# The first layer's weights in two transfers, the output projection's part issued earlier

## The chip, the cores and the metric

The kernel runs on eight NeuronCores of one Trainium2 chip, each with its own share of the work and no exchange between them. The metric is the device time in microseconds of the slowest core. Names used below: TensorE (PE) does matmuls, VectorE (DVE), ScalarE (ACT) and GpSimd (POOL) the elementwise work, and SyncE (SP) issues all the transfers (DMA) between the chip's memory and the cores' on-chip memory.

## What is computed

The input x is 4 x 512 x 128. Each token is normalised, then two branches are computed from the result and both are added to x.

```
xn  = layernorm(x)
out = x + causal_attention(xn)            # 8 heads of 16, with a rank-one bias per head
        + local_transformer(xn)           # 2 layers, below

layer(x): h = shift_token(x)
          q, k, v = split(h @ wqkv)       # 8 heads of 64; q, k scaled to norm 1, rotary
          o = attention over windows of 64 tokens and the window before
          x = x + o @ wo                  # the output projection, 512 -> 128
          h = layernorm(shift_token(x)) * lg + lb
          a, g = split(h @ w1 + b1)       # 128 -> 2 x 341
          x = x + (a * gelu(g)) @ w2 + b2 # 341 -> 128
```

## The kernel before

Each core computes 320 tokens of one sequence, with the tokens ahead of them that they need. All of it is held in on-chip memory. The local transformer's tokens are worked on in three tiles per layer (tiles 0 to 2 for the first layer, 3 to 5 for the second). From the output projection on, the 320 tokens are two chunks: chunk 0 is 192 tokens, chunk 1 is 128.

The order of the work is written out by hand, as a list of steps in the text `ORDER`. Every engine walks the same list and does its own part of each step, in that order; engines wait for one another by semaphores only. So a step such as `wo 0 0` (output projection, layer 0, chunk 0) is four matmuls on PE and two additions on VectorE, and `load 13` is a transfer issued by SyncE and nothing on the other engines. Steps that are named below:

- `load k`: SyncE issues one input transfer. Load 13 is the first layer's weights `lay[:, 0, :]`, load 14 the second layer's, load 15 the float constants `cf`, load 16 the second layer's query, key and value weights `Wf[:, 1, :]`, load 17 the last weights `tl`, load 18 the residual rows of x, in two transfers.
- `v n`: the values of tile n are copied from PSUM to `va` by ScalarE, and SyncE then copies half of them into `ve`, shifted by a window. SyncE waits for the copy first, so what stands behind `v n` in the list is issued after it.
- `split w`: SyncE moves pieces of the causal attention's queries or keys into the stacks `stq` and `stk`. `mmax g k` are the matmuls on these stacks whose row maxima are taken.
- `wo l j`, `centre l j`, `mlp l j c`, `w2 l j`: output projection, centring for the layer norm (with the constants `cf`), and the two halves of the MLP.
- `pv n s`, `wT n a`: attention output and the transpose of the softmax weights of tile n.

One row of `lay` holds, per partition and layer, the 512 columns of the output projection's weights, then 682 of `w1`, then 384 of `w2`: 1578 columns of four bytes. They come with one transfer and one semaphore, `s_lay[0]`. PE waits for it in `wo 0 0` and in `wo 0 1` (L1462), and again in each `mlp` step:

```
N_LAYER = NP * D + 2 * HID + NCH * D
Wo = lay[:, :, 0:NP * D].rearrange("p l (c n) -> p l c n", c=NP)
W1 = lay[:, :, NP * D:NP * D + 2 * HID]
W2 = lay[:, :, NP * D + 2 * HID:N_LAYER].rearrange("p l (c n) -> p l c n", c=NCH)
```

PE runs a few matmuls on zeros into an unused accumulator where it would otherwise stand (`ZEROS`); these are the rows with `acc<-zero` in the trace.

Of the kernel before, what the change touches and what calls it, by code (L numbers as in the profile page):

```python
# [27 lines left out]
B, T, D = 4, 512, 128  # L28
# [17 lines left out]
NP = FH // 2  # L46
# [163 lines left out]
mask 0 0@6, add 1 1/D, add 1 0, mask 0 1@2, ropeT 0 1@0, log 1, split 1, newton 1, max 0 0, mask 1 0@5, qkv 2 1@1,  # L210
v 1, score 0, mask 1 1@0, exp 0 0, max 0 1, norm 1 0, qkv 2 2@4, norm 1 1, add 2 1, rope 2 1, ropeT 1 0@6,
ropeT 1 1@1, norm 2 0, norm 2 1, rope 2 0, log 2, sums 2, exp 0 1, add 2 0/D, mask 2 0@3, score 1, newton 2,
max 1 0, mask 2 1@6, max 1 1, weights 0 0, v 2, mmax 0 0@1, load 18, mmax 0 1@2, ropeT 2 0/D@4, weights 1 0,
exp 1 0, ropeT 2 1/D@1, load 13, mmax 0 2@5, tables 1 0, load 15, weights 1 1/D, mmax 0 3@2, exp 1 1, wT 0 0@4,
max 2 0, score 2, tables 1 1, max 2 1, wT 1 0@1, neg 1, wT 1 1@0, mmax 0 4@5, pv 0 0/D@4, pv 1 0/D@2, exp 2 0,
weights 2 0, mmax 0 5@1, mmax 0 6@0, weights 2 1, mmax 1 0@5, wo 0 0@4, exp 2 1, wT 2 0@3, mmax 1 1@2, load 16,
mmax 1 2@1, centre 0 0/D@6, wT 2 1@0, tables 1 2, mmax 1 3@5, var 0 0@4, mmax 1 4@3, pv 2 0@2, rstd 0 0@1,
# [106 lines left out]
def build(nc, x_first, x_rest, x_rows, Wqkv, wqkv, in_first, in_after, rope, layers, tail, consts, masks, stack_rows, out):  # L324
# [31 lines left out]
    with ExitStack() as ctx:  # L356
# [3 lines left out]
        def sem(name):  # L360
            return ctx.enter_context(nc.semaphore(name))
# [25 lines left out]
        lay = sb("lay", [P, DEPTH, N_LAYER])  # L387
# [72 lines left out]
        s_after = sem("next_in")  # L460
        s_rope_rest = sem("rope_rest_in")
        s_wf = [sem(f"win_qkv_in{w}") for w in range(3)]
        s_lay = [sem(f"layer_weights_in{l}") for l in range(DEPTH)]
        s_wf1 = sem("win_qkv_in_next")
        s_tail = sem("main_out_weights_in")
# [352 lines left out]
        @block.sync  # L818
        def _(sp):
            def load(sp, k):  # L820

                if k == 0:
                    sp.dma_start(xi[:, :, :], x_first).then_inc(s_x[0], 16)
                elif k == 1:
                    sp.dma_start(xtok[:, :, :], x_rest).then_inc(s_x[1], 16)
                elif k < 5:
                    w = k - 2
                    sp.dma_start(Wf[:, 0, INNER * w:INNER * (w + 1)], wqkv[0, :, INNER * w:INNER * (w + 1)])\
                        .then_inc(s_wf[w], 16)
                elif k == 5:  # L830
                    sp.dma_start(first[:, :], in_first).then_inc(s_first, 16)
                elif k == 6:
                    sp.dma_start(rp[:, :, :, :, :], rope).then_inc(s_rope_rest, 16)
                elif k == 8:
                    sp.dma_start(after[:, :], in_after).then_inc(s_after, 16)
                elif k == 9:
                    sp.dma_start(Wm[:, :], Wqkv).then_inc(s_main, 16)
                elif k == 11:
                    sp.dma_start(cb[:, :, :].bitcast(U16), masks).then_inc(s_masks, 16)
                elif k == 12:  # L840
                    sp.dma_start(stk[KPAD:KM, :, :].bitcast(U16), stack_rows[0:KM - KPAD]).then_inc(s_rows_in, 16)
                    sp.dma_start(stq[KPAD:KMAX, :, :].bitcast(U16), stack_rows[KM - KPAD:, :, 0:OWN]).then_inc(s_rows_in, 16)
                elif k < 15:
                    l = k - 13
                    sp.dma_start(lay[:, l, :], layers[l]).then_inc(s_lay[l], 16)
                elif k == 15:
                    sp.dma_start(cf[:, :, :], consts).then_inc(s_consts, 16)
                elif k == 16:
                    sp.dma_start(Wf[:, 1, :], wqkv[1]).then_inc(s_wf1, 16)
                elif k == 17:  # L850
                    sp.dma_start(tl[:, :, :], tail).then_inc(s_tail, 16)
                else:
                    assert k == 18
                    for j in range(NCK):
                        sp.dma_start(xres[0:CHUNKS[j][2], slots(j), :], rows_of(x_rows, j)).then_inc(s_xr, 16)  # L855

            def stacks(w, p, sem_, n):

                sp.wait_ge(sem_, n)
                for r_, term in enumerate(TERMS):  # L860
                    if term[w] == p:
                        sp.dma_start((stq, stk)[w][MD * r_:MD * (r_ + 1), :, :], part[:, w, p, cols(w)])\
                            .then_inc(s_stk, 16)

            for st in steps:
                kind = st[0]

                if kind == "mqkv" and st[1] < 2:
                    stacks(st[1], 0, *ready("part0", st[1]))
                elif kind == "split":  # L870
                    w = st[1]
                    stacks(w, 1, s_p1, w + 1)
                    stacks(w, 2, s_p2, w + 1)
                elif kind == "load":
                    load(sp, st[1])
                elif kind == "mmaxT":

                    sp.wait_ge(s_mmT, 1)
                    for i in range(2):
                        sp.dma_start(stq[KMAX:KM, :, P * i:P * i + P], mmT[N_MAX * i:N_MAX * (i + 1), :])\  # L880
                            .then_inc(s_mst, 16)
                    for a in range(2):
                        sp.dma_start(stq[KMAX:KM, a:MH:2, 2 * P:OWN],
                                     mmT[2 * N_MAX:3 * N_MAX:2, WIN * a:WIN * a + WIN]).then_inc(s_mst, 16)
                elif kind == "v":

                    n = st[1]
                    l, t = tile_of(n)
                    i = t - TILE0
                    sp.wait_ge(*ready("v", n))  # L890
                    if i:
                        if l:
                            sp.wait_ge(done["pv"], valued(n - NTW))
                        sp.dma_start(ve[0:WIN, i, :, :], va[0:WIN, i, :, :]).then_inc(s_ve[i], 16)
                    if i + 1 < NTW:
                        if l:
                            sp.wait_ge(done["pv"], valued(n - NTW + 1))
                        if not packed(n):
                            sp.dma_start(ve[WIN:P, i + 1, :, :], va[WIN:P, i, :, :]).then_inc(s_ve[i + 1], 16)
                        else:  # L900
                            for a in range(2):
                                sp.dma_start(ve[WIN:P, 1, FH // 2 * a:FH // 2 * (a + 1), :], vp[WIN * a:WIN * a + WIN, :, :])\
                                    .then_inc(s_ve[1], 16)
                elif kind == "out":
                    j = st[1]
                    sp.wait_ge(s_yo, j + 1)
                    sp.dma_start(rows_of(out, j), yo[0:CHUNKS[j][2], slots(j), :]).then_inc(s_out, 16)
            sp.wait_ge(s_out, 16 * NCK)
# [394 lines left out]
        def _(pe):  # L1303
# [12 lines left out]
            for st in steps:  # L1316
# [27 lines left out]
                elif kind == "qkv":  # L1344
                    n = st[1]
                    l, t = tile_of(n)
# [46 lines left out]
                elif kind == "score":  # L1393

                    n = st[1]
                    l, t = tile_of(n)
# [30 lines left out]
                elif kind == "pv":  # L1427
                    n = st[1]
                    l, t = tile_of(n)
# [25 lines left out]
                elif kind == "wo":  # L1455
                    _, l, j = st
                    o = bank(st)[:, 0:width(j)]
                    for m in range(NTW):
                        if chunk_of(m) <= j:
                            for s in values_of(NTW * l + m):  # L1460
                                pe.wait_ge(*ready("pv", NTW * l + m, s))
                    pe.wait_ge(s_lay[l], 16)  # L1462
                    for c in range(NP):
                        i = mm(o, Wo[:, l, c, :], oT[:, c, chunk(j)], c == 0, c == NP - 1)
                    i.then_inc(done[kind], 1)
# [209 lines left out]
```

## Time and profile before

| | us |
|---|---|
| time before, median of 3 runs | 94.84 (94.34 to 95.09) |
| the profiled execution | 94.93 |
| its span on the slowest core (core 1) | 93.1 |
| spans of cores 0 to 7 | 91.5, 93.1, 92.4, 91.6, 92.2, 91.3, 92.5, 92.4 |
| PE busy on core 1 | 86.6 (93%) |
| DVE, ACT, POOL busy on core 1 | 75.6 (81%), 56.7 (61%), 33.7 (36%) |
| DMA, its share of the chain that ended last | 13% |

The span is the time from a core's first to its last instruction; the profiled execution's own time is 1.83 us more than the longest span. The granted clock of TensorE is 1.0 on all eight cores. Times in a timeline are microseconds from the span's start. For a transfer the profile has the time at which SyncE issued it and the time from the issue to the landing, and for an engine's idle time what ended it.

### The profile page before, as it was taken

The numbers are of one execution on the slowest core, as the hardware profiler recorded it, in microseconds if no ns is written. First come the engines' busy times: TensorE is split into PE (matmuls) and PEld (weight loads), VectorE is DVE, ScalarE is ACT, GpSimd is POOL, SyncE is SP. The second block draws the span as 40 slices with busy tenths as digits, with TensorE's granted clock in tenths as the row PEclk, the third lists the DMA queues.
The fourth block names the chain that finished last, engine by engine and source line by source line (L and its number), as shares of the span: only waits on it lengthen the run. The fifth ranks groups of instructions, "written<-read, shape, count | busy, mean of one in ns | idle before, by whom it ended". The sixth has DMA issues, their size and how long they took to land.

```text
span 93.1 us, 2542 instructions; the slowest of 8 cores (91.3 to 93.1 us)
## 1 busy us (share of the span) xinstructions
PE 86.6 (93%) x871; PEld 60.4 (65%) x871; DVE 75.6 (81%) x187; ACT 56.7 (61%) x176; POOL 33.7 (36%) x44
## 2 busy tenths in 40 slices
PE   5979999999999995999997999999999999999990
PEld 2326354543555883877976865667679677999980
DVE  0268999999989999496578799999999999944751
ACT  5004458478489496156521898999999892508520
POOL 4221007948949435702020228185642400032000
PEclk9999999999999999999999999999999999999999
DMA  1889605993654689400000002860004200000002
GB/s 48 97 242 314 227 6 144 173 115 70 144 86 112 87 198 314 163 0 7 0 0 0 3 11 67 189 260 0 11 0 83 71 0 0 0 7 0 0 0 70
DMA packets 5436, 7.73 MB, mean 83 GB/s; under 512 B 731, under 2 KB 4203, under 8 KB 5419
## 3 DMA queue, kind: packets, MB, share of 16 engines
q1 hardware_dynamic: 5424, 7.58, 34.4%
q8 instruction: 7, 0.11, 0.6%
q14 instruction: 5, 0.04, 0.2%
HBM read 5.07 MB, written 0.16 MB: 56 GB/s over the span
## 4 chain that ended last, share of the span: by engine, by line
PE 60%; DMA 13%; DVE 11%; ACT 5%; issue 4%; POOL 2%; SPq 2%; DVEq 0%; POOLq 0%; ACTq 0%
PE ps L1305 47%; DMA lay<-in_layers 9%; PE acc L1305 5%; DVE turns L1181 5%; DMA xtok<-in_x_rest 4%; PE ps L1425 3%; PE ps L1379 3%; DVE ss L1149 3%; POOL turns L671 2%; ACT L965 1%; SPq L855 1%; ACT sq L1014 1%; PE ps L1326 1%; ACT gl L1045 1%; ACT pw L1030 1%
## 5 line engine op out<-in xcount | busy, mean ns | idle before, releaser
L1305 PE MATMUL ps<-Wf,xs 128*64 128x128 f32 (+1 forms) x60 | 16.5, 432 | 0.6 <-DVE xs L1263 0.6
L671 POOL TENSOR_TENSOR turns<-turns,rn 128x512 f32<-128x512 f32 (+1 forms) x10 | 10.5, 1061 | 14.6 <-DVE rn L1167 14.4
L1030 ACT ACTIVATE pw<-ps,wmx 128x128 f32<-128x128 f32 (+1 forms) x40 | 13.9, 378 | 0.5 <-DVE wmx L1207 0.4
L1305 PE MATMUL acc<-zero 128*128 128x512 bf16 x36 | 11.3, 441 | 1.0 <-DVE zero L1064 1.0
L1181 DVE TENSOR_TENSOR turns<-ps,rt 128x1024 f32<-128x1024 f32 (+1 forms) x10 | 11.3, 1162 | 0.0
L1305 PE MATMUL ps<-cb 128*128 128x128 bf16 (+5 forms) x72 | 11.1, 258 | 0.0
L1014 ACT ACTIVATE sq<-ps 128x512 f32<-128x512 f32 (+1 forms) x11 | 6.2, 574 | 5.1 <-PE ps L1305 5.1
L662 POOL TENSOR_TENSOR turns<-turns 128x512 f32<-128x512 f32 x6 | 7.6, 1273 | 4.6 <-DVE turns L1181 4.6
L949 POOL TENSOR_TENSOR rl<-vl,mhalf 128x2 f32<-128x2 f32 (+1 forms) x4 | 2.5, 629 | 18.1 <-DVE vl L1233 18.1
L1305 PEld LDWEIGHTS ps<-Wf,xs 128*64 128x64 f32 (+1 forms) x60 | 6.4, 161 | 4.1 <-issue 3.5
L1030 ACT ACTIVATION_READ_ACCUMULATOR pw<-ps,wmx 128x1 f32 x40 | 8.9, 223 | 0.0
L1274 DVE TENSOR_REDUCE mmx<-ps 128x1 f32<-128x448 f32 (+2 forms) x14 | 8.7, 638 | 0.0
L632 ACT ACTIVATE pT<-ps 128x512 f32<-128x512 f32 x8 | 4.6, 605 | 5.9 <-PE ps L1425 5.7
L1305 PE MATMUL ps<-hc,lay 128*128 128x192 f32 (+3 forms) x48 | 7.7, 305 | 0.0
L1305 PEld LDWEIGHTS acc<-zero 128*128 128x128 bf16 x36 | 3.7, 111 | 6.0 <-issue 3.8
L1053 ACT ACTIVATE pm<-ps 128x512 f32<-128x512 f32 (+1 forms) x16 | 7.5, 570 | 0.0
L1252 DVE SCALAR_TENSOR_TENSOR gl<-ps,first,gl 128x192 f32<-128x192 f32 (+3 forms) x12 | 4.6, 382 | 2.9 <-ACT gl L1045 2.5
L1305 PEld LDWEIGHTS ps<-cb 128*128 128x128 bf16 (+2 forms) x72 | 5.4, 101 | 2.3 <-issue 2.0
L1149 DVE TENSOR_REDUCE ss<-sq 128x8 f32<-128x512 f32 (+1 forms) x11 | 6.7, 650 | 0.0
L740 POOL TENSOR_TENSOR pw<-pw,wrec 128x512 f32<-128x512 f32 (+1 forms) x6 | 5.8, 968 | 2.6 <-DVE wrec L1214 2.6
L1379 PE MATMUL ps<-xi,turns 128*128 128x128 f32 x42 | 6.5, 279 | 0.2 <-POOL turns L671 0.2
L1207 DVE TENSOR_REDUCE wmx<-ps 128x4 f32<-128x512 f32 (+2 forms) x12 | 6.4, 571 | 0.3 <-PE ps L1305 0.2
(132 smaller groups left out, 187.8 us busy)
## 6 DMA issues: line engine op xcount, KB each, us to landing
lay<-in_layers SPq DMA_DIRECT2D x2, 789.0 KB, 6.3
ve<-va SPq DMA_DIRECT2D x7, 128.0 KB, 2.4
Wf<-in_wqkv SPq DMA_DIRECT2D x3, 256.0 KB, 6.0
stk<-part SPq DMA_DIRECT2D x6, 128.0 KB, 3.9
Wf<-in_wqkv SPq DMA_DIRECT2D x1, 768.0 KB, 10.1
stq<-part SPq DMA_DIRECT2D x6, 80.0 KB, 3.2
after<-in_after SPq DMA_DIRECT2D x1, 224.0 KB, 7.4
cb<-in_masks SPq DMA_DIRECT2D x1, 224.0 KB, 7.1
```

What stands on the lines that cost most here:

```text
L662: eng.tensor_tensor(cos, cos, sin[:, :, ::-1, :], ALU.add)\
L671: eng.tensor_tensor(qk[:, b, hs, :], qk[:, b, hs, :], rn[:, b, hs].rearrange("p (h a) -> p h a", a=1).to_broadcast([P, hs.stop - hs.start, ...
L740: eng.tensor_tensor(at, at, wrec[:, b, blocks(a)].rearrange("p (c a) -> p c a", a=1).to_broadcast([P, NP, k]), ALU.mult).then_inc(made_by( ...
L1014: act.activation(sq[:, n % 2, hs, :], bank(st)[:, 0:FD * (hs.stop - hs.start)] .rearrange("p (h d) -> p h d", d=FD), ACT.Square)\
L1030: act.activation(at, src[:, keys_of(n) * c:keys_of(n) * (c + 1)], ACT.Exp, bias=wmx[:, b, k:k + 1], accum_out=wsum[:, b, k:k + 1]).then_in ...
L1053: act.activation(pm[:, k, 0:exp_width(k)], bank(st)[:, 0:exp_width(k)], ACT.Exp).then_inc(s_pm, 1)
L1149: dve.tensor_reduce(ss[:, b, hs], sq[:, b, hs, :], AX.X, ALU.add).then_inc(s_ss, 1)
L1181: dve.tensor_tensor(turns[:, b, :, hs, :], raw.rearrange("p (k h d) -> p k h d", k=1, d=FD).to_broadcast([P, 2, many, FD]), rope_table(n, ...
L1207: dve.tensor_reduce(wmx[:, b, k:k + e], src, AX.X, ALU.max, negate=True).then_inc(s_wmx, 1)
L1274: dve.tensor_reduce(mmx[:, to:to + n], src, AX.X, ALU.max, negate=True).then_inc(s_mmx, 1)
L1305: return pe.matmul(o, a, b, start=start, stop=stop)
L1379: i = pe.transpose(o[:, P * c:P * c + P], qk[:, n % 2, h:h + 2, :].rearrange("p h d -> p (h d)"), identf)
```

## The change

Load 13 is split. Its first 512 columns, the output projection's weights, get a semaphore of their own and are issued ahead of step `v 2`, that is, before SyncE waits for the third tile's values. The other 1066 columns become load 19, which is issued right behind the residual rows of x (load 18), and keep the old semaphore. PE's output projection of the first layer waits for the new semaphore, its MLP for the old one. No arithmetic is changed.

```diff
-max 1 0, mask 2 1@6, max 1 1, weights 0 0, v 2, mmax 0 0@1, load 18, mmax 0 1@2, ropeT 2 0/D@4, weights 1 0,
-exp 1 0, ropeT 2 1/D@1, load 13, mmax 0 2@5, tables 1 0, load 15, weights 1 1/D, mmax 0 3@2, exp 1 1, wT 0 0@4,
+max 1 0, mask 2 1@6, max 1 1, weights 0 0, load 13, v 2, mmax 0 0@1, load 18, load 19, mmax 0 1@2, ropeT 2 0/D@4, weights 1 0,
+exp 1 0, ropeT 2 1/D@1, mmax 0 2@5, tables 1 0, load 15, weights 1 1/D, mmax 0 3@2, exp 1 1, wT 0 0@4,
...
+        s_wo0 = sem("first_output_weights_in")
         s_lay = [sem(f"layer_weights_in{l}") for l in range(DEPTH)]
...
-                elif k < 15:
-                    l = k - 13
-                    sp.dma_start(lay[:, l, :], layers[l]).then_inc(s_lay[l], 16)
+                elif k == 13:
+                    sp.dma_start(lay[:, 0, 0:NP * D], layers[0, :, 0:NP * D]).then_inc(s_wo0, 16)
+                elif k == 14:
+                    sp.dma_start(lay[:, 1, :], layers[1]).then_inc(s_lay[1], 16)
+                elif k == 19:
+                    sp.dma_start(lay[:, 0, NP * D:], layers[0, :, NP * D:]).then_inc(s_lay[0], 16)
...
-                    pe.wait_ge(s_lay[l], 16)
+                    pe.wait_ge(s_lay[l] if l else s_wo0, 16)
```

SyncE's queue between the last stack pieces (`stk<-part`) and the second layer's weights, before the change. `ve<-va` are the copies of the values, `xres` the residual rows, and the row of 1578 columns is load 13:

```order
L862 DMA stk<-part 16x8x512 [waits main_part2]
L894 DMA ve<-va 64x512 [waits v_A]
L899 DMA ve<-va 64x512
L894 DMA ve<-va 64x512 [waits v_A]
L855 DMA xres<-in_x_rows 96x2x128
L855 DMA xres<-in_x_rows 128x128
L845 DMA lay<-in_layers 128x1578
L847 DMA cf<-in_consts 128x256
L849 DMA Wf<-in_wqkv 128x1536
```

The same stretch after it:

```order
L866 DMA stk<-part 16x8x512 [waits main_part2]
L898 DMA ve<-va 64x512 [waits v_A]
L903 DMA ve<-va 64x512
L845 DMA lay<-in_layers 128x512
L898 DMA ve<-va 64x512 [waits v_A]
L859 DMA xres<-in_x_rows 96x2x128
L859 DMA xres<-in_x_rows 128x128
L849 DMA lay<-in_layers 128x1066
L851 DMA cf<-in_consts 128x256
L853 DMA Wf<-in_wqkv 128x1536
```

The 512 columns now stand ahead of the second wait for values; the other 1066 stand where the whole load stood, and nothing else has moved.

PE before the change, at the output projection of chunk 0. The matmuls with `lay` are `wo 0 0`, those ahead of them belong to `mmax 1 0`, those behind to `wT 2 0`; in brackets stand the semaphores that an instruction waits for:

```order
L1305 MATMUL ps<-stk,stq 128x448 [waits stack_rows_in,masks_in,main_stacks_in,main_max]
L1305 MATMUL ps<-cb 128x128
L1305 MATMUL ps<-oT,lay 128x192 [waits pv_D,layer_weights_in0]
L1305 MATMUL ps<-oT,lay 128x192 x3
L1425 MATMUL ps<-xi,pw 128x128 [waits wn_P,win_exp]
```

PE after it, the same place:

```order
L1309 MATMUL ps<-stk,stq 128x448 [waits stack_rows_in,masks_in,main_stacks_in,main_max]
L1309 MATMUL ps<-cb 128x128
L1309 MATMUL ps<-oT,lay 128x192 [waits pv_D,first_output_weights_in]
L1309 MATMUL ps<-oT,lay 128x192 x3
L1429 MATMUL ps<-xi,pw 128x128 [waits wn_P,win_exp]
```

Only the semaphore's name has changed in PE's row; the order of the instructions is the same on PE, VectorE, ScalarE and GpSimd.

## Rows read from the trace of the kernel before

**Rows 1.** The list of cores: span, and mean granted TensorE clock.

```profile
core 0: 91.5 us, clock 1.000
core 1: 93.1 us, clock 1.000
core 2: 92.4 us, clock 1.000
core 3: 91.6 us, clock 1.000
...
core 6: 92.5 us, clock 1.000
core 7: 92.4 us, clock 1.000
```

**Rows 2.** Core 1, the chain that ended last: start, duration, what.

```profile
29.18 7.92 DMA lay<-in_layers
```

**Rows 3.** Core 1, timeline of PE: start, duration, line, operation, idle before it.

```profile
35.97 0.22 PE L1305 MATMUL ps<-cb 128*128 128x128 bf16 x1
37.23 1.54 PE L1305 MATMUL ps<-oT,lay 128*128 128x192 f32 x8 [1.05 <-DMA lay<-in_layers]
...
39.70 0.56 PE L1305 MATMUL ps<-xa,cf 128*128 128x192 f32 x2
...
44.60 1.47 PE L1305 MATMUL ps<-hc,lay 128*128 128x192 f32 x8
```

**Rows 4.** Core 0, timeline of PE, the same place.

```profile
35.54 0.22 PE L1305 MATMUL ps<-cb 128*128 128x128 bf16 x1
35.67 1.54 PE L1305 MATMUL ps<-oT,lay 128*128 128x192 f32 x8
```

**Rows 5.** Core 2, timeline of PE, the same place.

```profile
36.21 0.22 PE L1305 MATMUL ps<-cb 128*128 128x128 bf16 x1
36.59 1.54 PE L1305 MATMUL ps<-oT,lay 128*128 128x192 f32 x8 [0.15 <-DMA lay<-in_layers]
```

**Rows 6.** Cores 6 and 7, timeline of PE, a row of each.

```profile
36.69 1.54 PE L1305 MATMUL ps<-oT,lay 128*128 128x192 f32 x8 [0.83 <-DMA lay<-in_layers]
...
36.46 1.54 PE L1305 MATMUL ps<-oT,lay 128*128 128x192 f32 x8 [0.45 <-DMA lay<-in_layers]
```

**Rows 7.** Core 1, timeline of SyncE's issues: start and duration of the issue.

```profile
24.52 0.58 SPq L899 DMA_DIRECT2D ve<-va  x1
27.53 0.46 SPq L894 DMA_DIRECT2D ve<-va  x1
...
29.18 0.43 SPq L845 DMA_DIRECT2D lay<-in_layers  x1
29.64 0.44 SPq L847 DMA_DIRECT2D cf<-in_consts  x1
```

**Rows 8.** Core 1, issues with KB and us to landing; last, the three first `Wf`.

```profile
tl<-in_tail SPq DMA_DIRECT2D x1, 192.0 KB, 2.6
...
cf<-in_consts SPq DMA_DIRECT2D x1, 128.0 KB, 7.8
...
DMA to landing us min/median/max: 5.3/6.0/7.1
```

**Rows 9.** Core 2, busy time by microsecond; at the end clock, DMA share, GB/s.

```profile
26.00:27.00 1.00, 1.00 (x30) 0.76 (x32) 0.94 (x4) 0.95 (x6) 0.00 (x0) 1.00 1.09 131
27.00:28.00 1.00, 0.79 (x19) 0.34 (x9) 0.76 (x2) 0.74 (x3) 0.73 (x1) 1.00 0.58 111
```

**Rows 10.** Core 2: SyncE's issues, the last `stk`'s landing, PE at `mmax 0 0`.

```profile
21.45 3.03 SPq L862 DMA_DIRECT2D stk<-part  x3
...
25.19 0.60 SPq L899 DMA_DIRECT2D ve<-va  x1
...
stk<-part SPq DMA_DIRECT2D x1, 128.0 KB, 3.8
...
27.77 0.35 PE L1305 MATMUL ps<-stk,stq 98*128 98x448 bf16 x1 [0.21 <-issue]
```

## The prediction

> **What bounds the kernel now.** I read five views in this order. First the list of cores [rows 1]: every core keeps the full granted clock, and the spans run up to 93.1 us. The time is that of the slowest core, here core 1; the profiled execution took 94.93 us, so 1.83 us lie around its span. Second, core 1's chain of work that ended last [rows 2]. It is almost all TensorE (PE, 93% busy), with one long transfer in the middle: the first layer's weights, issued at 29.18 us, carry the chain for 7.92 us.
>
> Third, PE's timeline around that transfer on core 1 [rows 3]. The last small matmul ahead of the output projection `wo 0 0` starts at 35.97 us. `wo 0 0` itself starts at 37.23, after 1.05 us of idle time that the weights' landing ends. Core 0 shows the same place without that wait [rows 4]: 35.54 and 35.67, so the projection follows 0.13 us after that matmul starts. Core 1 without the wait would start it at 35.97 + 0.13 = 36.10 us, which is 1.13 us earlier.
>
> Fourth, the same place on the other cores. Core 2 reaches it latest by its own work, 36.21 us [rows 5]. Without the wait it would start `wo 0 0` at 36.34 instead of 36.59, 0.25 us earlier. Cores 6 and 7 idle 0.83 and 0.45 us there [rows 6]. On cores 1 and 2 the shift (1.13, 0.25) was 0.08 and 0.10 more than the idle time (1.05, 0.15), so I add 0.09: 0.92 and 0.54 us. Core 4 waits too, and its span is shorter than theirs. Core 0 does not wait, and core 3 with 91.6 us is as early as core 0.
>
> Then the stretch from the start of `wo 0 0` to the end of the span, the tail. Core 1: 93.1 - 37.23 = 55.87 us. Core 0, which did not wait: 91.5 - 35.67 = 55.83. Core 2: 92.4 - 36.59 = 55.81. Core 6: 92.5 - 36.69 = 55.81. Core 7: 92.4 - 36.46 = 55.94 [rows 1, 3 to 6]. A core that waited and one that did not have the same tail within 0.2 us, so nothing behind the projection makes up for the wait, and what is saved there should reach the end whole.
>
> **The change, part by part.**
>
> *The output projection's weights go ahead.* They are 512 of 1578 columns, 256 of 789 KB. On core 1 SyncE issues the values' copy of the second tile at 24.52 us, and then stands until 27.53 for ScalarE's copy of the third tile's values [rows 7]. The new issue falls into that gap. An issue takes about 0.45 to 0.6 us there, and more than 2 us are free, so it costs nothing; were the gap not there, everything behind it on SyncE would come 0.5 us later, which matters only to the transfers weighed below.
>
> When does it land? Issued at about 25.15 us. The quick bound is the 192 KB tail load, alone on the queue, 2.6 us from issue to landing: 27.8 us. The slow bound is the three loads of the same 256 KB shape at the start, with a dozen others around them, 7.1 us at most: 32.3 us [rows 8]. Core 2 issues some 0.7 us later: 33.0. It is needed at 36.10 on core 1 and at 35.67 on core 0. Even by the slow bound over 2 us are left, so the wait is gone on every core. I take 3.5 us, between the two but near the quick bound, since the queue empties just then: on core 2 the engines' share falls from 1.09 to 0.58 in the microsecond after 27 us [rows 9].
>
> A rule of the Trainium skill (DMA: Bandwidth & Descriptors, Anatomy of one DMA) puts a transfer at about 2.0 us fixed plus its bytes over 436 GB/s. For 256 KB that estimate is 2.6 us, where the trace has 2.6 us for 192 KB, so they nearly agree. The same rule speaks against a split, which pays the fixed part twice. Here the second part's fixed time would run beside the first's, so by the rule too the sum stays.
>
> *The rest, 1066 columns or 533 KB,* is issued where the whole was, 29.18 us. Before, all 789 KB had landed by 37.1 us; with 256 KB fewer ahead it cannot reasonably be later. Its first reader is now `mlp 0 0 0`, which started at 44.60 [rows 3] and moves to 44.60 - 1.13 = 43.47. That is 6 us of cover; cost nothing.
>
> *The constants `cf`* are issued at 29.64 as before and landed 7.8 us later, at 37.44 [rows 7, 8]. `centre 0 0` reads them. It started at 39.70, 2.47 us behind `wo 0 0` [rows 3], and would move to 38.57. So 1.1 us are left if `cf` gains nothing. It should gain: 256 KB fewer stand before it.
>
> *The copy of the third tile's values* now stands behind 256 KB on the queue. It is issued at 27.53; by the slow bound of 7.1 us it lands at 34.6. Its reader is `pv 2 0`, which stands behind `centre 0 0` in the list and so is later than 38.57. Cost nothing. The residual x is read by the last additions alone.
>
> *The added semaphore* changes only what two matmul groups wait for. Nothing on VectorE, ScalarE or GpSimd moves in its order.
>
> *The sum.* New spans: core 1 93.1 - 1.13 = 91.97; core 2 92.4 - 0.25 = 92.15; core 7 92.4 - 0.54 = 91.86; core 6 92.5 - 0.92 = 91.58; core 4 no later than these; cores 0 and 3 unchanged, 91.5 and 91.6. The slowest becomes core 2, and the span goes from 93.1 to 92.15. So of core 1's 1.13 us only 0.95 count. 94.93 - 0.95 = 93.98 us. The median of the runs before, 94.84, is 0.09 below the profiled one; with the whole 0.95 that would give 93.89. I take 94.0, since another execution's slowest core need not be one that waits so long.
>
> **The rivals.**
>
> *A, little gain.* Which core is slowest, and whether that core waits, is settled anew in each execution. If the slowest is usually one that is late by its own first loads, as core 2 is, it gains what core 2 gains: 0.25 us, 94.84 - 0.25 = 94.6. For it: core 2 is only 0.7 us behind core 1. Against: cores 1, 6 and 7, three of the four longest spans, all idle at least 0.45 us, and core 0, among the shortest, never waits.
>
> *B, more gain.* In the executions that are not profiled the landing may be later than core 1's, or all cores start evenly as cores 0 and 3 do. With the whole 1.13 us counted: 93.7. With the slowest at core 3's 91.6 us: 94.84 - 1.5 = 93.3.
>
> *C, slower: the early weights hold up the main attention's stacks.* `mmax 0 0` waits for the last stack row's transfer `stk`. On core 2 SyncE ends its issues at 24.48, the last, issued at about 23.9, lands 3.8 us later, at 27.7, and `mmax 0 0` starts at 27.77 after idling 0.21 us [rows 10]. The new 256 KB are issued on core 2 at about 25.8, before that landing. At the 131 GB/s of the microsecond from 26 [rows 9] they take 2.0 us of the queue. If `stk` had to share all of it, `mmax 0 0` would be up to 2 us late, and the kernel would end at 93.98 + 2.0 = 96.0. It decides once the delay on core 2 passes 0.95 us. Against: the `stk` bytes are issued first, on the same queue, and the copies of values issued behind it, the last at 25.19, did not keep it from landing in 3.8 us. Half of that delay gives 95.0, no change.
>
> On one queue descriptors are started in order, says the Trainium skill (DMA: Bandwidth & Descriptors, Queues, rings and completion order). By that rule C would not happen at all; no row here shows two such transfers crossing.
>
> *D, the wait is only exchanged.* `cf` lands no earlier and late: it would take over from 37.44, and `centre 0 0` needs it at 38.57. It costs only beyond a further 1.1 us, and if it took the whole 0.95 us back the time would be 94.9. I put D at nearly nothing.
>
> **How the numbers follow.** My forecast, 93.98 within 0.4 (93.6 to 94.4): 50 in 100. A: 22. B: 14. C: 7. D and the half of C: 7. The predicted time is 94.0 us. The range runs from 93.4, which leaves out the far end of B, to 94.8, which takes in A and D and leaves C out. One per cent of 94.84 is 0.95 us, about what a measurement of this kernel tells from no change. The forecast sits right on that bound: faster by over 1% means below 93.89, which holds for B and for a little under half of the forecast's own spread, together 0.37; within 1% the rest of it with A and D, 0.57; slower by over 1%, above 95.79, is the larger part of C, 0.06.
>
> **What the profile after would show.** Right: the load of 512 columns is issued near 25 us on each core and lands by 30; no core idles for `lay` before `wo 0 0`, which starts by 36.4 us on all eight; the tail from there is 55.8 to 55.9 us; the slowest core ends near 92.2 us. Wrong: `mmax 0 0` idling more than 0.4 us or `stk` taking over 4.7 us to land (C), an idle time of PE before `centre 0 0` (D), or spans of the cores spread as before although the wait is gone (A).

## The result and the profile after

| | before | after |
|---|---|---|
| time, median (us) | 94.73 (94.04 to 95.32, 22 runs) | 94.14 (93.81 to 94.39, 22 runs) |
| ratio | | 0.9934, 95% interval 0.9919 to 0.995 |
| the profiled execution (us) | 94.93 | 93.91 |
| its slowest span (us) | 93.1 (core 1) | 92.1 (core 3) |
| PE busy on the slowest core | 86.6 (93%) | 87.1 (95%) |
| DMA, its share of the chain that ended last | 13% | 7% |

The changed kernel takes 0.59 us less, two thirds of a per cent, and the interval excludes no change. The two profiled executions differ by more, 1.02 us. Much of what follows is about that difference between one pair of executions and the medians. A few executions of the experiments below were in a slower state of the chip; the ratios leave them out, the medians do not.

The list of cores of the changed kernel, which answers to [rows 1]: span and granted clock.

```profile
core 0: 91.5 us, clock 1.000
core 1: 91.7 us, clock 1.000
core 2: 91.3 us, clock 1.000
core 3: 92.1 us, clock 1.000
core 4: 91.8 us, clock 1.000
core 5: 91.3 us, clock 1.000
core 6: 91.7 us, clock 0.997
core 7: 92.0 us, clock 0.998
```

Before, five cores lay above 92 us; now one does. The slowest is core 3, which was among the shortest before.

PE's timeline on core 3 of the changed kernel, which answers to [rows 3]: start, duration, engine, line, what it does, and in brackets any idle time ahead.

```profile
36.06 0.22 PE L1309 MATMUL ps<-cb 128*128 128x128 bf16 x1
36.19 1.54 PE L1309 MATMUL ps<-oT,lay 128*128 128x192 f32 x8
...
38.66 0.56 PE L1309 MATMUL ps<-xa,cf 128*128 128x192 f32 x2
...
43.56 1.47 PE L1309 MATMUL ps<-hc,lay 128*128 128x192 f32 x8
```

`wo 0 0` follows 0.13 us behind the last small matmul, with no idle time. `centre 0 0` (the row with `cf`) and the first MLP step (with `hc,lay`) have none either. SyncE's queue on the same core, which answers to [rows 7]:

```profile
24.59 0.59 SPq L903 DMA_DIRECT2D ve<-va  x1
25.23 0.58 SPq L845 DMA_DIRECT2D lay<-in_layers  x1
27.63 0.46 SPq L898 DMA_DIRECT2D ve<-va  x1
...
29.27 0.43 SPq L849 DMA_DIRECT2D lay<-in_layers  x1
29.74 0.43 SPq L851 DMA_DIRECT2D cf<-in_consts  x1
```

The new load (L845) goes into the gap ahead of the third tile's values. The view of the tile `lay` on core 3 gives its time from issue to landing. First the load of 512 columns (after the number of issues: how long the issue took in ns, and its start), then the rest:

```profile
L845 SPq DMA_DIRECT2D lay<-in_layers x1: 581/581/581, 25.2 to 25.2; - x1
...
DMA to landing us min/median/max: 3.4/3.4/3.4
```

```profile
L849 SPq DMA_DIRECT2D lay<-in_layers x1: 429/429/429, 29.3 to 29.3; - x1
...
DMA to landing us min/median/max: 6.0/6.0/6.0
```

The output projection's weights are there at 25.2 + 3.4 = 28.6 us and are needed at 36.19. On all eight cores the landing takes 3.4 us in this execution. The rest is there at 29.3 + 6.0 = 35.3 and is needed at 43.56.

The last transfer of the stack `stk`, which rival C is about, on core 1: issued at 23.0 us, landed 3.9 us later.

```profile
L866 SPq DMA_DIRECT2D stk<-part x1: 583/583/583, 23.0 to 23.0; - x1
...
DMA to landing us min/median/max: 3.9/3.9/3.9
```

What PE waited for on core 3, in total, times and longest:

```profile
PE acc L1309 <- DVE zero L1068: 1.0, 1, 1.0
PE ps L1309 <- DVE xs L1267: 0.6, 1, 0.6
PE ps L1309 <- ACT oT L633: 0.2, 1, 0.2
PE ps L1309 <- ACT xT L633: 0.2, 1, 0.2
PE ps L1383 <- POOL turns L672: 0.2, 1, 0.2
```

No DMA is in the list. The 7% of DMA that are left in the chain (the table above) are one load at its head, the constants `first`, of 6.31 us.

### The profile page after: what moved, and what is told of

It reads as the page before. It is cut to its first block, busy times and chain, and to the rows that moved or that the text cites. A ratio compares the mean times of both kernels' runs of the same rounds, so it can differ in the third digit from the quotient of the medians.

```text
span 92.1 us, 2543 instructions; the slowest of 8 cores (91.3 to 92.1 us)
## 1 busy us (share of the span) xinstructions
PE 87.1 (95%) x871; PEld 60.6 (66%) x871; DVE 75.7 (82%) x187; ACT 56.7 (62%) x176; POOL 33.7 (37%) x44
## 3 DMA queue, kind: packets, MB, share of 16 engines
q1 hardware_dynamic: 5568, 7.58, 35.2%
## 4 chain that ended last, share of the span: by engine, by line
PE 71%; DVE 7%; DMA 7%; ACT 4%; issue 4%; POOL 2%; SPq 1%; DVEq 0%; ACTq 0%; POOLq 0%
PE ps L1309 55%; DMA first<-in_first 7%; PE ps L1383 6%; PE acc L1309 5%; PE ps L1429 5%; DVE turns L1185 3%; POOL turns L672 2%; ACT L969 1%; DVE ss L1153 1%; ACT sq L1018 1%; ACT gl L1049 1%; ACT xT L633 1%; DVE turns L663 1%; PE ps L1489 1%; DVE xs L1267 1%
```

## The experiments

Three questions were open. Is the wait in `wo 0 0` all that the change removes, and does it need the split? Do bytes that are issued early hold up the stacks, as rival C had it? And why do the medians show less than the profiles? Each kernel is compared with runs of the kernel before on the same chip. Their median is 94.68 us for the early place, the split at the old place, the late transfer and the load ahead of the stacks; 94.56 for the zeros, the other order of the first loads and the first of the runs with fewer bytes behind; and 94.31 for the second of these and for both kernels once more.

### The whole transfer at the early place

The kernel before with load 13 moved as it is, 789 KB in one piece.

```diff
-max 1 0, mask 2 1@6, max 1 1, weights 0 0, v 2, mmax 0 0@1, load 18, mmax 0 1@2, ropeT 2 0/D@4, weights 1 0,
-exp 1 0, ropeT 2 1/D@1, load 13, mmax 0 2@5, tables 1 0, load 15, weights 1 1/D, mmax 0 3@2, exp 1 1, wT 0 0@4,
+max 1 0, mask 2 1@6, max 1 1, weights 0 0, load 13, v 2, mmax 0 0@1, load 18, mmax 0 1@2, ropeT 2 0/D@4, weights 1 0,
+exp 1 0, ropeT 2 1/D@1, mmax 0 2@5, tables 1 0, load 15, weights 1 1/D, mmax 0 3@2, exp 1 1, wT 0 0@4,
```

> Edit: the kernel before, with the whole load of the first layer's weights (789 KB, one transfer) issued ahead of step v 2, at about 25.1 us instead of 29.2. Theory 1 (the wait at the output projection is all there was to win, and any landing before about 35.4 us is early enough): the whole load takes 5 to 8 us from its issue, lands by 33 us, PE does not idle for it, and the time is that of the changed kernel, ratio 0.993 to the kernel before, between 0.990 and 0.997. Theory 2 (the split is needed, because 789 KB that early hold up what is issued behind them: the third tile's values for pv 2 0, the constants for centre 0 0): PE idles ahead of centre 0 0 or pv 2 0 and the ratio is 1.00 or more.

Measured: 93.98 us, ratio 0.9922 (0.9894 to 0.9951). Core 3, the view of the tile `lay` again:

```profile
L845 SPq DMA_DIRECT2D lay<-in_layers x1: 579/579/579, 25.2 to 25.2; - x1
...
DMA to landing us min/median/max: 8.3/8.3/8.3
```

It lands at 25.2 + 8.3 = 33.5 us, a little later than was expected, and 5.9 to 8.3 us after its issue over the cores. No core idles for it. The last `stk` transfer, with 789 KB right behind it on the queue, lands in 3.8 to 3.9 us, as in the kernel before and in the changed one. So the early place alone gives what the change gives, within the intervals, and bytes issued behind the stacks do not hold them up.

### The split at the old place

The changed kernel with both parts where the whole had been.

```diff
-max 1 0, mask 2 1@6, max 1 1, weights 0 0, load 13, v 2, mmax 0 0@1, load 18, load 19, mmax 0 1@2, ropeT 2 0/D@4, weights 1 0,
+max 1 0, mask 2 1@6, max 1 1, weights 0 0, v 2, mmax 0 0@1, load 18, load 13, load 19, mmax 0 1@2, ropeT 2 0/D@4, weights 1 0,
```

> Edit: the split alone. The 512 columns of the output projection are issued behind the residual rows, at about 29.2 us, the other 1066 columns directly behind them. Theory 1 (only the landing of what wo 0 0 reads counts): 256 KB at this place land 3.5 to 5 us after their issue, at 33 to 34 us, before PE is ready at 35.4 to 36.4 us. PE does not idle, and the ratio is that of the changed kernel, 0.993, between 0.990 and 0.997. Theory 2 (the place ahead of v 2 is what helps, the queue behind 29 us is too slow even for 256 KB): it lands after 36 us, and the ratio is between 0.997 and 1.00. That the queue is slow in the microseconds from 30 to 33 speaks for theory 2.

Measured: 94.17 us, ratio 0.9945 (0.9921 to 0.9969). The slowest landing of the first part is core 4's, here by the same view of the stretch around its issue:

```profile
L845 SPq DMA_DIRECT2D lay<-in_layers x1: 428/428/428, 29.1 to 29.1; - x1
...
DMA to landing us min/median/max: 6.1/6.1/6.1
```

29.1 + 6.1 = 35.2 us, and `wo 0 0` starts there at 36.03 without idle time. The landing takes 3.3 to 6.1 us over the cores, up to 1.1 us longer than was expected, yet no core waits. Within the intervals the split alone gives the gain as well. Either half of the change suffices: 256 KB land early enough from 29 us, and 789 KB from 25 us. Only 789 KB from 29 us do not.

### The whole transfer made late

The kernel before with another load of the same kind (`Wf`, load 16) ahead of load 13, which is issued later.

```diff
-exp 1 0, ropeT 2 1/D@1, load 13, mmax 0 2@5, tables 1 0, load 15, weights 1 1/D, mmax 0 3@2, exp 1 1, wT 0 0@4,
+exp 1 0, ropeT 2 1/D@1, load 16, mmax 0 2@5, tables 1 0, load 13, load 15, weights 1 1/D, mmax 0 3@2, exp 1 1, wT 0 0@4,
...
-weights 2 0, mmax 0 5@1, mmax 0 6@0, weights 2 1, mmax 1 0@5, wo 0 0@4, exp 2 1, wT 2 0@3, mmax 1 1@2, load 16,
+weights 2 0, mmax 0 5@1, mmax 0 6@0, weights 2 1, mmax 1 0@5, wo 0 0@4, exp 2 1, wT 2 0@3, mmax 1 1@2,
```

> Edit: the kernel before, with the second layer's 768 KB of query, key and value weights issued ahead of the first layer's weights, where those were; these follow. Theory 1 (one-for-one: a later landing moves wo 0 0 and everything behind it, with a tail of 55.8 to 55.9 us on every core): the weights land near 39.5 to 40.2 us, all eight cores idle 3 to 4 us at wo 0 0, the slowest span is about 40.2 + 55.9 = 96.1, the time about 97.6 to 98.2 us, ratio 1.030 to 1.036, and the cores' spans lie closer together than before, since the landing and not their own work sets them. Theory 2 (some of a delay is made up behind it): a tail under 55 us, ratio under 1.02.

Measured: 99.77 us, ratio 1.0514 (1.0454 to 1.0575), above what was expected. From the list of cores:

```profile
core 0: 93.6 us, clock 1.000
...
core 2: 97.0 us, clock 0.982
...
core 5: 92.8 us, clock 1.000
...
core 7: 97.6 us, clock 0.983
```

PE's timeline at `wo 0 0`, core 0 and then core 2:

```profile
37.76 1.54 PE L1305 MATMUL ps<-oT,lay 128*128 128x192 f32 x8 [1.71 <-DMA lay<-in_layers]
```

```profile
39.69 2.30 PE L1305 MATMUL ps<-oT,lay 128*128 128x192 f32 x8 [3.38 <-DMA lay<-in_layers]
```

The tail from there is 93.6 - 37.76 = 55.84 us on core 0, the same as before, and 97.0 - 39.69 = 57.31 on core 2, 1.5 us more. Core 2's windows of one microsecond show why. The columns are the window, then PE, PE's weight loads, VectorE, ScalarE and GpSimd with their instructions, then the granted clock, the DMA share and GB/s.

```profile
39.00:40.00 1.00, 0.31 (x2) 0.34 (x3) 0.00 (x0) 0.00 (x0) 0.12 (x1) 1.00 0.05 17
40.00:41.00 1.00, 1.00 (x6) 1.00 (x5) 0.00 (x0) 0.00 (x0) 0.00 (x0) 0.66 0.00 0
41.00:42.00 1.00, 1.00 (x5) 0.91 (x4) 0.00 (x0) 0.00 (x0) 0.00 (x0) 0.50 0.00 0
...
43.00:44.00 1.00, 1.00 (x6) 0.76 (x5) 0.63 (x2) 0.54 (x1) 0.00 (x0) 0.64 0.00 0
44.00:45.00 1.00, 1.00 (x12) 0.86 (x10) 0.84 (x3) 0.58 (x2) 0.00 (x0) 1.00 0.00 0
```

After 3.38 us of idle time the granted clock falls to 0.50, the level of 1.2 GHz. The eight matmuls of `wo 0 0` take 2.30 us instead of 1.54. The cores whose idle time was 1.65 and 1.71 us (5 and 0) keep the full clock and the tail of 55.8 to 55.9. The six that idled 2.77 to 3.83 us lose 1.3 to 1.5 us more each. So the wait is one-for-one as long as it is short; a longer one costs the clock on top. The expectation had left this out.

### Late, but with PE kept busy

The same late transfer, with 16 matmuls on zeros ahead of `wo 0 0`.

```diff
-ZEROS = {("qkv", 0, 0): 3, ("qkv", 0, 1): 2, ("mqkv", 0): 5, ("qkv", 2, 2): 3, ("ropeT", 1, 0): 1, ("ropeT", 1, 1): 2,
+ZEROS = {("wo", 0, 0): 16, ("qkv", 0, 0): 3, ("qkv", 0, 1): 2, ("mqkv", 0): 5, ("qkv", 2, 2): 3, ("ropeT", 1, 0): 1, ("ropeT", 1, 1): 2,
```

> Edit: the kernel whole_late (first layer's weights behind the second layer's 768 KB), with 16 matmuls on zeros ahead of PE's wait at wo 0 0 (16 x 0.213 = 3.4 us), so that PE works while it has to wait. In whole_late the cores that idled 2.8 to 3.8 us came back at a granted clock of 0.5 for about 3 us and had a tail of 57.2 to 57.4 us, and the two that idled 1.7 us stayed at 1.0 with 55.8 to 55.9. Theory 1 (the extra 1.4 us are the clock, and the idle time before brought it down): the granted clock stays at 1.0, the tail is 55.8 to 56.0 on every core, the cores whose weights land late end 1.3 us sooner than in whole_late, the time is 97.7 to 98.5 us, ratio 1.032 to 1.041, and cores whose weights land by 37.7 lose up to 1.7 us by the filling. Theory 2 (the extra tail is contention or a step behind that is late with the constants cf): the tail stays at 57.2 us or more.

Measured: 97.29 us, ratio 1.0285 (1.0232 to 1.0338), against 1.0514 without the zeros on another chip. Core 1, PE's timeline:

```profile
36.13 3.61 PE L1305 MATMUL acc<-zero 128*128 128x512 bf16 x16
39.67 1.54 PE L1305 MATMUL ps<-oT,lay 128*128 128x192 f32 x8
```

And its window behind that, with the columns as above:

```profile
40.00:41.00 1.00, 1.00 (x8) 1.00 (x7) 0.00 (x0) 0.00 (x0) 0.00 (x0) 1.00 0.00 0
```

The projection starts as late as core 2's did in the run above, 39.67 against 39.69, yet the clock stays at 1.00 and the tail is 95.6 - 39.67 = 55.93 us. The tails of all cores are 55.7 to 55.9. This shows that the extra 1.4 us (57.31 - 55.93) came from the clock, and the clock from PE's standing still. The ratio is a little below the range given: in this execution the weights landed sooner, 8.7 us after their issue on average over the cores against 9.3 in the run above. On five cores they were there before the zeros ended, on cores 1, 4 and 7 (at 39.5, 38.9 and 39.4 us) about when they ended. The zeros also have a price. Cores 0 and 5, which had waited briefly, went from 93.6 and 92.8 to 95.0 and 94.4 us.

### Ahead of the stacks

The changed kernel with load 13 ahead of `split 1`, so that its 256 KB are issued before the transfers of the stacks.

```diff
-mask 0 0@6, add 1 1/D, add 1 0, mask 0 1@2, ropeT 0 1@0, log 1, split 1, newton 1, max 0 0, mask 1 0@5, qkv 2 1@1,
+mask 0 0@6, add 1 1/D, add 1 0, mask 0 1@2, ropeT 0 1@0, log 1, load 13, split 1, newton 1, max 0 0, mask 1 0@5, qkv 2 1@1,
...
-max 1 0, mask 2 1@6, max 1 1, weights 0 0, load 13, v 2, mmax 0 0@1, load 18, load 19, mmax 0 1@2, ropeT 2 0/D@4, weights 1 0,
+max 1 0, mask 2 1@6, max 1 1, weights 0 0, v 2, mmax 0 0@1, load 18, load 19, mmax 0 1@2, ropeT 2 0/D@4, weights 1 0,
```

> Edit: the changed kernel, with the 256 KB issued ahead of the last three pieces of the key stack instead of behind the second tile's value copies, at about 20.7 us. Everything else in place. Theory 1 (on one queue what is ahead delays what is behind, and bytes behind do not delay what is ahead): the last stk piece is issued 0.1 to 0.6 us later and lands 0.5 to 1.5 us later than in the changed kernel, mmax 0 0 then idles on every core, and the time is 0.3 to 1.2 us above the changed kernel, ratio to the kernel before 0.997 to 1.006. Theory 2 (the queue has room there too: ScalarE's and GpSimd's split steps, not the queue, set when the last stk piece goes out): mmax 0 0 starts as in the changed kernel, ratio 0.993.

Measured: 94.59 us, ratio 0.9972 (0.9943 to 1.0002). By the middle value more than half of the gain is gone, but the interval still touches that of the changed kernel (0.9919 to 0.995), so the times alone do not settle it. On core 3 the load is issued at 20.01 us. The last `stk` transfer of that core, by the view of its tile, and then `mmax 0 0` in PE's timeline:

```profile
L866 SPq DMA_DIRECT2D stk<-part x1: 583/583/583, 24.1 to 24.1; - x1
...
DMA to landing us min/median/max: 4.6/4.6/4.6
```

```profile
28.75 0.35 PE L1309 MATMUL ps<-stk,stq 98*128 98x448 bf16 x1 [1.14 <-issue]
```

The profile names no releaser for this idle time ("issue"), but it ends when `stk` lands, at 24.1 + 4.6 = 28.7 us. `stk` lands 4.4 to 5.0 us after its issue on the eight cores instead of 3.8 to 3.9. `mmax 0 0` idles 1.14 us on core 3, 0.71 and 0.47 on cores 7 and 1, 0.2 on cores 5 and 6, and not at all on cores 0, 2 and 4, where the expectation had every core.

The trace also shows that part of this is made up again. From the first matmul of the main attention (`xT,Wm`) to `wo 0 0` the cores of the changed kernel take 24.5 to 24.7 us. Here core 1 takes 24.72 us, core 7 24.85 and core 3 36.95 - 11.68 = 25.27. So an idle time of 0.47 us at `mmax 0 0` costs nothing by `wo 0 0`, 0.71 costs about 0.1, and 1.14 costs 0.56. Core 3 ends at 92.9 us and is the slowest; core 0, which does not idle there and starts `xT,Wm` only at 11.95 us, ends at 92.5. The danger of rival C is real for bytes that are issued ahead of the stacks; behind them no harm was seen. And a delay at `mmax 0 0` is not one-for-one as rival C priced it.

### The first loads in another order

Here the question is what makes the slowest core slow once the wait is gone. The changed kernel with the constants `first` (load 5) ahead of load 2, the first of the first layer's `Wf`.

```diff
-stats 0, load 0, stats 1, load 1, load 2, xn 0, xT 0@0, qkv 0 0@1, load 5, load 3, load 9, xn 1, load 4, load 6,
+stats 0, load 0, stats 1, load 1, load 5, load 2, xn 0, xT 0@0, qkv 0 0@1, load 3, load 9, xn 1, load 4, load 6,
```

> Edit: the changed kernel, with load 5 (norm scales, first rotary tables, small constants, 217 KB) issued ahead of load 2 (256 KB of layer 0's query weights), so third instead of fourth. It asks what sets the slowest core once the wait at the output projection is gone. Theory 1 (the landing of load 5 does: in the changed kernel the slowest core's chain runs through it and VectorE idles 0.31 us for it there; everything from the first main-attention matmul on is the same on all cores): it lands about 0.5 us sooner, the start of the matmuls xT,Wm on the slow cores comes 0.2 to 0.3 us sooner, ratio to the kernel before 0.988 to 0.992, against 0.9934 for the changed kernel. Theory 2 (another first load takes over: qkv 0 0 now waits for load 2, or qkv 0 1 for load 3): PE idles for Wf and the ratio is 0.993 or more.

Measured: 93.95 us, ratio 0.9939 (0.9911 to 0.9967), the same as the changed kernel. PE's waits on core 1 have this line, which had 0.2 us in the changed kernel:

```profile
PE ps L1309 <- DMA Wf<-in_wqkv: 0.9, 1, 0.9
```

`Wf` is waited for by 0.88 us on core 1, 0.83 on core 6 and about 0.2 on cores 2 and 5; in the profile of the changed kernel it was 0.2 on core 1 and 0.6 on core 4. The slowest core is core 3 again. There `first` (load 5 in the edit) now lands at 1.6 + 5.4 = 7.0 us instead of 8.4, but VectorE waits 1.16 us for the tokens `xtok`, and the matmuls `xT,Wm` start at 11.44 us, against 11.48 in the changed kernel. One wait at the start was exchanged for another, and the late cores did not come forward.

### Fewer bytes behind the transfer

Two runs ask whether what SyncE issues behind load 13 slows its landing. In the first, load 16 was moved only in the list:

```diff
-weights 2 0, mmax 0 5@1, mmax 0 6@0, weights 2 1, mmax 1 0@5, wo 0 0@4, exp 2 1, wT 2 0@3, mmax 1 1@2, load 16,
+weights 2 0, mmax 0 5@1, mmax 0 6@0, weights 2 1, mmax 1 0@5, wo 0 0@4, exp 2 1, wT 2 0@3, mmax 1 1@2,
...
-mask 3 0@5, rstd 0 1@4, qkv 3 0@3, qkv 3 2@2, mmaxT@1, rope 3 0, mlp 0 1 0@6, v 3, mlp 0 1 1@0, mlp 0 1 2@4, log 3,
+mask 3 0@5, rstd 0 1@4, qkv 3 0@3, qkv 3 2@2, load 16, mmaxT@1, rope 3 0, mlp 0 1 0@6, v 3, mlp 0 1 1@0, mlp 0 1 2@4, log 3,
```

> Edit: the kernel before, with the second layer's 768 KB issued behind step mmaxT's transfers (so after 50 us), to see whether bytes issued behind the first layer's weights slow these down. The time itself is worse, since layer 1's first matmuls then wait for about 10 us. Theory 1 (bytes behind do not slow what is ahead): lay lands 6 to 8 us after its issue on most cores, as in the kernel before (7.9 us on core 1). Theory 2 (the 768 KB right behind take part of the engines' time): lay lands within 5 us, as the second layer's load did alone (4.8 us on core 1), and PE does not idle at wo 0 0.

This edit missed its aim. No instruction that SyncE waits for lies between the two places, so its queue was as before. What it gave is one more look at the kernel before: 93.83 us in a single run, idle time for `lay` on cores 4 (0.30 us) and 7 (0.16) only, and the longest span, 92.0 us, on core 4. It is a quick execution: the other recorded runs of the kernel before begin at 93.97 us.

The second holds load 16 back for certain:

```diff
                 elif k == 16:
+                    sp.wait_ge(done["wo"], 1)
                     sp.dma_start(Wf[:, 1, :], wqkv[1]).then_inc(s_wf1, 16)
```

> Edit: the kernel before, with one wait added on SyncE: the second layer's 768 KB are issued only once PE has done wo 0 0. (less_behind had moved this load in the written list only; between the two places SyncE has nothing to do, so its queue was that of the kernel before, and that run is one more look at the kernel before.) Theory 1 (bytes behind do not slow what is ahead): lay lands 5.6 to 7.9 us after its issue, as in the two looks at the kernel before, PE idles 0.2 to 1.1 us for it on some cores, ratio 0.997 to 1.003. Theory 2 (the 768 KB directly behind take part of the engines' time): lay lands within 5 us of its issue on every core, PE never idles for it, ratio 0.990 to 0.996. In both the 768 KB land by 46 us, before layer 1's first matmuls near 48.5 us.

Measured: 93.94 us, ratio 0.9957 (0.9939 to 0.9976). On core 2 the load of `Wf` is now issued at 37.96 us, behind the start of `wo 0 0`. The 789 KB, issued at the old place, landed in 4.8 to 7.0 us, mean 5.9. In the three profiled executions with that queue unchanged (the kernel before, the kernel before once more, and the run above) it was 5.8 to 7.9 us, mean 6.9; 5.5 to 7.5, mean 6.6; and 5.6 to 7.2, mean 6.5. No core reports idle time for `lay`. The ratio and the missing idle time are as the second theory had them; the landings came out between the two. That the edit gives as much as the whole change did on that chip is measured (0.9957 against 0.9958). That it does so because the bytes behind the transfer slow it is likely and not shown for certain: the means differ by 0.6 to 1.0 us, while those of the late transfer, whose queue is the same in both of its runs, differ by 0.6 (9.3 and 8.7). Whether it is the core's own traffic or its neighbours' was not separated, since the edit is the same on all cores.

### Both kernels once more

The kernel before and the changed one again, on the chip of the run with the added wait.

> Edit: none, the kernel before, for one more profiled execution. Theory 1 (the profiled execution on which the sum was made was slower than the usual one: 93.1 us on its slowest core where the others' median is 92.8): the slowest core is at 92.4 to 92.9 us, three to five cores idle for lay at wo 0 0, at most 0.9 us, and the slowest core without its wait would still be at 92.0 us or above. Theory 2 (the wait is always about 1 us on the slowest core): 1.0 us or more of idle time on the slowest core.

> Edit: none, the changed kernel, beside the others on one chip. Theory 1 (no core idles for lay in any execution, and what is left of the spread between cores comes from the first loads): ratio 0.990 to 0.997, spans from 91.2 to 92.5 us with a median slowest core near 92.3 us, no idle time for lay, a tail of 55.8 to 56.0 us. Theory 2 (the gain depends on the chip): ratio outside 0.990 to 0.997.

Measured: the kernel before 94.45 us, ratio 1.0001 (0.9971 to 1.0032), and the changed one 93.97 us, ratio 0.9958 (0.9942 to 0.9975). In the changed one's second profile no core idles for `lay`, the tail is 55.7 to 56.0 us, and the slowest core ends at 92.2 us. The longer spans of this second profile of the kernel before:

```profile
core 1: 92.1 us, clock 1.000
...
core 3: 92.2 us, clock 1.000
...
core 5: 92.3 us, clock 1.000
core 6: 92.0 us, clock 1.000
```

And `wo 0 0` in PE's timeline on cores 5, 3 and 6 in turn:

```profile
36.40 1.54 PE L1305 MATMUL ps<-oT,lay 128*128 128x192 f32 x8 [0.18 <-DMA lay<-in_layers]
```

```profile
36.29 1.54 PE L1305 MATMUL ps<-oT,lay 128*128 128x192 f32 x8
```

```profile
36.23 1.54 PE L1305 MATMUL ps<-oT,lay 128*128 128x192 f32 x8 [0.65 <-DMA lay<-in_layers]
```

Core 6 waits 0.65 us and is not the slowest. The slowest, core 5, waits 0.18, and core 3, which ends 0.1 us sooner, does not wait at all. Without the waits core 3 would be the slowest at 92.2 us. By the prediction's own sum the change is worth 0.1 us in this execution, where in [rows 1, 3] it was worth 0.95. That is what the first theory had said, though the slowest core's 92.3 us lie just under its range.

## Why the prediction was right in its mechanism and too high in its term

The forecast of 94.0 us stands against a median of 94.14 us, inside the range of 93.4 to 94.8 and within 1% of the kernel before. That it came within 0.14 us is partly luck: the gain was forecast as 94.84 - 94.0 = 0.84 us and measured as 0.59, and 0.11 of the difference was hidden because the kernel before measured 94.73 and not 94.84. Step by step:

- **The issue in SyncE's gap.** As predicted: 25.23 us on core 3, and the copy of the third tile's values at 27.63, against 27.53 on core 1 before [rows 7].
- **The landing, 3.5 us taken.** It measured 3.4 us on every core of the profile after, 3.4 to 3.5 when the changed kernel was run once more, and 3.4 to 5.1 in the run with the other order of the first loads. The estimate by the Trainium skill's rule (DMA: Bandwidth & Descriptors, Anatomy of one DMA), which that section gives for transfers issued by GpSimd where these are issued by SyncE, was 2.6 us, 0.8 us short. At the old place, amid other traffic, the same transfer took 3.3 to 6.1 us.
- **The wait gone on every core.** `wo 0 0` starts at 35.36 to 36.19 us on the eight cores, all below the 36.4 of the prediction, with no idle time for `lay`.
- **The rest and `cf` hidden.** The rest lands 8.3 us before its reader. `cf` lands 5.9 us after its issue at 29.74, at 35.6, instead of 7.8 us [rows 8], so D has nothing for it. PE has no idle time ahead of either reader. No idle time of `pv 2 0` for the copy of the third tile's values was seen.
- **The tail one-for-one.** It is 55.8 to 56.0 us on all cores, as before. The late transfer shows the same for waits up to 1.7 us, and its limit.
- **C, the stacks held up.** Refuted as it was put: `stk` lands in 3.8 to 3.9 us with 256 or with 789 KB behind it, and `mmax 0 0` idles at most 0.26 us, on core 6. The Trainium skill's rule on a single queue (DMA: Bandwidth & Descriptors, Queues, rings and completion order), by which descriptors are started in order, agrees with both placings: behind the stacks nothing, ahead of them up to 1.14 us of idle time, of which 0.56 us is left at `wo 0 0`.
- **The sum, 0.95 us from 93.1 to 92.15.** This is the term that was mis-sized. It was taken from one execution, in which the longest wait happened to fall on the slowest core. Three executions of the kernel before give 0.95, 0.1 and, worked out in the same way from core 4's 92.0 us and the 91.8 of cores 0 and 2, about 0.2 us. The medians of the longest span on the last chip are 92.5 us over 28 runs of the kernel before and 92.2 over 12 of the changed one. The time fell by 0.59 us in the first 22 runs of each, and by 0.4% on the last chip. The prediction's list of new spans had core 3 unchanged at 91.6 us. In the profile after it is 92.1 us, with a tail of 55.91, so the spread of the cores is settled anew each time.

So the result lies between the forecast and rival A. In the profile after, the slowest core is late by its own first loads, as A had it, and in the second profile of the kernel before a core that does not wait ends within 0.1 us of the slowest. On core 3 of the changed kernel the chain begins with the load of `first`, 6.31 us, and an operation of VectorE on it waits 0.31 us for it; on core 5, the shortest, it does not wait. The operation's row on core 3 and then on core 5:

```profile
8.44 0.20 DVE L1104 TENSOR_SCALAR first<-first 128x64 f32<-128x64 f32 x1 [0.31 <-DMA first<-in_first]
```

```profile
7.60 0.19 DVE L1104 TENSOR_SCALAR first<-first 128x64 f32<-128x64 f32 x1
```

Core 3 is 0.84 us behind there, by this wait and by what came before it. From the first main matmul to `wo 0 0` it takes 36.19 - 11.48 = 24.71 us:

```profile
11.48 0.84 PE L1309 MATMUL ps<-xT,Wm 128*128 128x256 f32 x4 [0.17 <-ACT xT L633]
```

On core 5 the same matmul starts at 10.63 and `wo 0 0` at 35.36, 24.73 us later. Hence core 3's 0.8 us of lateness are there before 12 us. The change does not touch them. That such cores can decide the slowest span was read from profiles; that this is what caps the gain was not tested by an edit, since the only one tried exchanged a wait for another.

## What to carry to other kernels

When a metric is that of the slowest of several cores and their spread is about as large as the wait to be removed, take the gain from several executions. The sum from one profile is an upper case when the longest wait lies on the slowest core. A transfer that is late by a microsecond can be mended by an earlier issue, by a split, or by holding back what is issued behind it: here each alone gave the gain within the intervals, so the simplest will do. Put the early bytes behind the small transfers that are needed first, not ahead of them.

## What the runs showed of the hardware that was not expected

- A wait of PE of 1.7 us cost no more than itself (tail 55.84 and 55.88 us). After waits of 2.8 to 3.8 us the granted clock was lowered (0.50 to 0.66 in four windows of one microsecond on core 2), and they cost 1.3 to 1.5 us more. Matmuls on zeros in the gap kept the clock at 1.00 and the tail at 55.7 to 55.9 us.
- Bytes issued behind a small transfer on the same queue did not slow it (`stk`, 3.8 to 3.9 us with 256 or 789 KB behind it); 256 KB issued ahead of it made it 4.4 to 5.0 us. The 789 KB landed in 6.5 to 6.9 us on average with the next layer's weights behind them and in 5.9 without, in one execution of the latter. Whether that is the bytes behind, and whose traffic it is, is open.
- PE's idle time at `mmax 0 0` is partly made up before `wo 0 0` (0.47 us costs nothing, 1.14 us costs 0.56), that at `wo 0 0` is not.
- The same 789 KB took from 5.8 to 7.9 us on the eight cores of one execution. Which core gets the slow landing changes from one execution to the next.
